# Placing edges into slots: products moved from VectorE to GpSimd, and keys read from PSUM

**Trace summary.** How to read it: one execution, slowest core, us unless ns; L and a number is a source line. 1 busy time by engine, 2 the same in 40 slices (tenths; PEclk the granted TensorE clock), 3 DMA queues, 4 the chain that set the end, 5 groups by cost and what they waited for, 6 DMA issues and landing times. The chain is left out here.

```text
span 8590.7 us, 563302 instructions
## 1 busy us (share of the span) xinstructions
PE 7389.3 (86%) x228719; PEld 6256.3 (73%) x228719; DVE 6537.0 (76%) x13043; ACT 4070.9 (47%) x9117; POOL 5531.3 (64%) x5698
## 2 busy tenths in 40 slices
PE   3757758799999999999999999499999999949794
PEld 3646658799999999999999999244454454449794
DVE  6889879988888888888988888444444444478787
ACT  1349969844444444444444444244444444424242
POOL 2510000088888888888888888477777777738384
PEclk9999965599999999999999999799999999979797
DMA  5300046699999999999999999333323333249495
GB/s 85 106 29 0 0 126 246 249 313 339 339 341 340 338 338 338 337 340 338 344 338 338 340 336 341 95 79 79 78 77 79 76 82 76 62 172 340 156 340 164
DMA packets 833483, 1832.18 MB, mean 213 GB/s; under 512 B 245310, under 2 KB 306774, under 8 KB 831838
## 3 DMA queue, kind: packets, MB, share of 16 engines
q1 hardware_dynamic: 752974, 1777.08, 58.5%
q0 software_dynamic: 59776, 46.03, 4.6%
q10 hardware_dynamic: 20624, 7.81, 0.5%
HBM read 1667.67 MB, written 157.79 MB: 212 GB/s over the span
## 5 line engine op out<-in xcount | busy, mean ns | idle before, releaser
L1493 PE MATMUL banks<-arena 128*128 128x48 bf16 x58800 | 2355.2, 184 | 3.9 <-issue 3.9
L1493 PEld LDWEIGHTS banks<-arena 128*128 128x128 fp8e4 x58800 | 2273.6, 95 | 2.7 <-issue 2.6
L1459 DVE TENSOR_TENSOR banks<-banks,wslot 128x384 f32<-128x384 f32 (+1 forms) x3600 | 1985.3, 569 | 341.6 <-PE banks L1493 304.4
L1393 POOL TENSOR_TENSOR arena<-arena 128x768 bf16<-128x768 f32 (+2 forms) x1200 | 1838.3, 1540 | 424.0 <-DVE arena L1463 415.4
L1325 ACT CAST arena<-banks 128x384 bf16<-128x384 f32 (+1 forms) x2400 | 1178.7, 493 | 1870.4 <-DVE banks L1459 1685.8
L1493 PE MATMUL banks<-xc,arena 128*128 128x48 bf16 x24500 | 1945.8, 184 | 62.3 <-DVEq L1472 14.9
L1493 PEld LDWEIGHTS banks<-xc,arena 128*128 128x128 fp8e4 x24500 | 1867.2, 95 | 164.7 <-issue 105.0
L1775 POOL DMA_INDIRECT f<-node_table,idx x1568 | 1554.8, 992 | 557.9 <-issue 466.6
L1463 DVE TENSOR_TENSOR arena<-banks,arena 128x384 f32<-128x384 f32 (+1 forms) x2400 | 1350.5, 574 | 94.5 <-ACT arena L1325 1.5
L1507 PE MATMUL banks<-arena 32*128 32x144 bf16 x80400 | 1375.0, 222 | 23.5 <-issue 15.7
L1507 PEld LDWEIGHTS banks<-arena 32*128 32x128 bf16 x80400 | 1261.6, 93 | 50.9 <-issue 20.0
(11 more groups left out here) (386 smaller groups left out, 13360.5 us busy)
## 6 DMA issues: line engine op xcount, KB each, us to landing
arena<-onehots SPq DMA_DIRECT2D x1200, 512.0 KB, 4.8
arena<-onehots SPq DMA_DIRECT2D x1500, 256.0 KB, 5.2
arena<-onehots SPq DMA_DIRECT2D x300, 576.0 KB, 5.8
arena<-onehots SPq DMA_DIRECT2D x300, 544.0 KB, 5.3
arena<-in_dst SPq DMA_DIRECT2D x195, 512.0 KB
arena<-onehots SPq DMA_DIRECT2D x300, 288.0 KB
onehots<-arena SPq DMA_DIRECT2D x100, 768.0 KB, 3.2
arena<-key_rows SPq DMA_DIRECT2D x196, 196.0 KB
```

The lines of the kernel that those rows point to most:

```text
L1393: nc.gpsimd.tensor_tensor(mp_low[b], mp_rest[b], mp_mid[b], ALU.subtract).then_inc(lo_done[b], 1)
L1459: nc.vector.tensor_tensor(bank, bank, w, ALU.mult).then_inc(m_done, 1)
L1493: m = nc.tensor.matmul(to, g_ring[b][:, i * P:(i + 1) * P], x_part, start=c == 0, stop=c == 2)
```

**Timings so far.**

| quantity | value |
|---|---|
| median of the runs shown | 8582.66 us |
| the profiled execution, its own time | 8592.49 us |
| its span, first to last instruction | 8590.7 us |
| busy share PE / DVE / ACT / POOL | 86% / 76% / 47% / 64% |
| placing: first to last start of the summing matmuls | 574.8 to 1125.3 us |

**Reference program.**

```python
def step(f, _):
    msg = f[src] * edge_weight[:, None]
    agg = jax.ops.segment_sum(msg, dst, num_segments=n)
    return ((1.0 - ALPHA) * agg + ALPHA * feat_0, None)
x = _layernorm(x + scan(step, x, length=10))
x = _layernorm(x + _L1_gnn_ref(...))   # edge MLP, mean over the target
x = _layernorm(x + _L2_gnn_ref(...))   # normalised by degrees
x = _layernorm(x + _L3_gnn_ref(...))   # graph convolution, batch norm
```

**Change tried.** GpSimd makes the products of slots 0 to 5 (VT = 6) in one instruction of 6 x 2 x 64 = 768 elements; ScalarE makes those of slots 6 and 7, four activations instead of eight. VectorE makes no products. `by_row` becomes f32 with the slots outermost, and is made from `iota` and a key in PSUM, as are the tiles: `src_tile` and `slot_row` now lie side by side in `slot_keys`, and ScalarE copies the 16 keys of a group to PSUM bank 2 + u, two groups ahead, after the tiles of the group that used the bank before. The two bf16 copies at the start go. The core of the diff:

```diff
-        src_tile = part(14604, NG * TILES).rearrange("p (g k) -> p g k", k=TILES)
-        slot_row = part(16172, NG * TILES).rearrange("p (g k) -> p g k", k=TILES)
+        slot_keys = part(14604, NG * 2 * TILES).rearrange("p (g c k) -> p g c k", c=2, k=TILES)
+        src_tile, slot_row = slot_keys[:, :, 0, :], slot_keys[:, :, 1, :]
...
+            VT = 6
-            by_row = [part(at, TILES * CAP, BF16).rearrange("p (n k) -> p n k", k=TILES) for at in (23244, 25804)]
+            by_row = [part(at, TILES * 2 * CAP).rearrange("p (k n) -> p k n", k=TILES) for at in (25804, 26316)]
+            keys_ps = [banks[:, 2 + u, 0:2 * TILES].rearrange("p (c k) -> p c k", c=2) for u in range(2)]
...
                 @block.scalar
+                    def show_keys(g, u):
+                        nc.scalar.copy(keys_ps[u], slot_keys[:, bass.ds(g, 1), :, :].rearrange("p a c k -> p (a c) k")).then_inc(keys_shown, 1)
+                    def make_values(g, u):
+                        act.wait_ge(summed, g + 1)
+                        nc.scalar.copy(value_now[:, u, :], slot_val[:, bass.ds(g, 1), VT:TILES, :]...).then_inc(value_picked, 1)
+                        act.wait_ge(value_picked, g + 1)
+                        act.wait_ge(row_hot, g + 1)
+                        for j in range(2 * (TILES - VT)):
+                            k, v = VT + j // 2, j % 2
+                            m = nc.scalar.activation(values[u][:, k, v, :], by_row[u][:, k, :], ACT.Copy, scale=value_now[:, u, j:j + 1])
+                        m.then_inc(valued_a, 1)
+                    for u in range(2):
+                        show_keys(u, u)
+                    with act.Fori(0, NG // 2 - 1) as t:
+                            make_values(g, u)
+                            act.wait_ge(tile_hot, g + 1)
+                            show_keys(g + 2, u)
...
+                @block.gpsimd
+                    def make_values(g, u):
+                        shape = [P, VT, 2, 2 * CAP]
+                        pool.wait_ge(summed, g + 1)
+                        pool.wait_ge(row_hot, g + 1)
+                        nc.gpsimd.tensor_tensor(values[u][:, 0:VT, :, :], by_row[u][:, 0:VT, :].unsqueeze(2).broadcast_to(shape),
+                                                slot_val[:, bass.ds(g, 1), 0:VT, :]....broadcast_to(shape),
+                                                ALU.mult).then_inc(valued, 1)
...
                 @block.vector
                     def make_rows(g, u):
+                        dve.wait_ge(keys_shown, g + 1)
                         dve.wait_ge(valued, g + 1)
                         dve.wait_ge(valued_a, g + 1)
-                        nc.vector.tensor_tensor(by_row[u], rows_rep, row_keys[:, bass.ds(g, 1), :].broadcast_to([P, 2 * CAP, TILES]), ALU.is_equal).then_inc(row_hot, 1)
+                        nc.vector.tensor_tensor(by_row[u], iota[:, 0:2 * CAP].unsqueeze(1).broadcast_to(shape),
+                                                keys_ps[u][:, 1, :].unsqueeze(2).broadcast_to(shape), ALU.is_equal).then_inc(row_hot, 1)
-                    def make_values(g, u):
-                        (512 products of slots 0 to 3)
                     def make_tiles(g, u):
                         nc.vector.tensor_tensor(by_tile[u], iota[:, 0:NSB]...,
-                                                src_tile[:, bass.ds(g, 1), :]...unsqueeze(2).broadcast_to(shape),
-                                                ALU.is_equal).then_inc(tile_hot, 1)
+                                                keys_ps[u][:, 0, :].unsqueeze(2).broadcast_to(shape), ALU.is_equal).then_inc(tile_hot, 1)
...
-                    nc.vector.tensor_copy(rows_rep, iota_b[:, 0:2 * CAP]...).then_inc(prepared, 1)
-                    nc.vector.tensor_copy(row_keys, slot_row).then_inc(prepared, 1)
                     def turn(g, u, more):
                         if more:
                             make_rows(g + 2, u)
                         add_slots(g, u)
                         if more:
-                            make_values(g + 2, u)
                             make_tiles(g + 2, u)
```

More of the change, by code:

```diff
@@ L909, in place_slots @@
             held, local = stage()
+            VT = 6
             slots = part(0, NGRP * QB4 * NSB)
             by_tile = [part(21660 + u * TILES * NSB, TILES * NSB).rearrange("p (k n) -> p k n", k=TILES) for u in range(2)]
-            by_row = [part(at, TILES * CAP, BF16).rearrange("p (n k) -> p n k", k=TILES) for at in (23244, 25804)]
[L913 to L916, removed]
+            by_row = [part(at, TILES * 2 * CAP).rearrange("p (k n) -> p k n", k=TILES) for at in (25804, 26316)]
+            value_now = part(28900, 4 * TILES).rearrange("p (u j) -> p u j", u=2)[:, :, 0:2 * (TILES - VT)]
+            keys_ps = [banks[:, 2 + u, 0:2 * TILES].rearrange("p (c k) -> p c k", c=2) for u in range(2)]
+            valued_a, value_picked, free_seen, rows_seen, keys_shown = (local(f"place_{n}") for n in ("valued_a", "value_picked", "free_seen", "rows_seen", "keys_shown"))
             values = [part(23756 + u * TILES * P, TILES * P).rearrange("p (k v n) -> p k v n", k=TILES, v=2) for u in range(2)]
@@ L922, in _ @@
                 def _(act):
-                    with act.Fori(0, NG // 2) as t:
+                    def show_keys(g, u):
+                        nc.scalar.copy(keys_ps[u], slot_keys[:, bass.ds(g, 1), :, :].rearrange("p a c k -> p (a c) k")).then_inc(keys_shown, 1)
+                    def make_values(g, u):
+                        act.wait_ge(summed, g + 1)
+                        act.sem_inc(free_seen, 1)
+                        nc.scalar.copy(value_now[:, u, :], slot_val[:, bass.ds(g, 1), VT:TILES, :].rearrange("p a k v -> p (a k v)")).then_inc(value_picked, 1)
+                        act.wait_ge(value_picked, g + 1)
+                        act.sem_inc(free_seen, 1)
+                        act.wait_ge(row_hot, g + 1)
+                        act.sem_inc(free_seen, 1)
+                        for j in range(2 * (TILES - VT)):
+                            k, v = VT + j // 2, j % 2
+                            m = nc.scalar.activation(values[u][:, k, v, :], by_row[u][:, k, :], ACT.Copy, scale=value_now[:, u, j:j + 1])
+                        m.then_inc(valued_a, 1)
@@ L924, in _ @@
+                    for u in range(2):
+                        show_keys(u, u)
+                    with act.Fori(0, NG // 2 - 1) as t:
                         for u in range(2):
                             g = t * 2 + u
-                            act.wait_ge(summed, g + 1)
+                            make_values(g, u)
+                            act.wait_ge(tile_hot, g + 1)
                             act.sem_inc(free_seen, 1)
-                            nc.scalar.copy(value_now[:, u, :], slot_val[:, bass.ds(g, 1), HALF:TILES, :].rearrange("p a k v -> p (a k v)")).then_inc(value_picked, 1)
@@ new lines, in _ @@
+                    for u in range(2):
+                        make_values(NG - 2 + u, u)
+                @block.gpsimd
+                def _(pool):
+                    def make_values(g, u):
+                        shape = [P, VT, 2, 2 * CAP]
+                        pool.wait_ge(summed, g + 1)
+                        pool.sem_inc(rows_seen, 1)
+                        pool.wait_ge(row_hot, g + 1)
+                        pool.sem_inc(rows_seen, 1)
+                        nc.gpsimd.tensor_tensor(values[u][:, 0:VT, :, :], by_row[u][:, 0:VT, :].unsqueeze(2).broadcast_to(shape),
+                                                slot_val[:, bass.ds(g, 1), 0:VT, :].rearrange("p a k v -> p (a k) v").unsqueeze(3).broadcast_to(shape),
+                                                ALU.mult).then_inc(valued, 1)
+                    with pool.Fori(0, NG // 2) as t:
+                        for u in range(2):
+                            make_values(t * 2 + u, u)
@@ L940, in make_rows @@
                     def make_rows(g, u):
+                        shape = [P, TILES, 2 * CAP]
+                        dve.wait_ge(keys_shown, g + 1)
                         dve.wait_ge(valued, g + 1)
                         dve.wait_ge(valued_a, g + 1)
-                        nc.vector.tensor_tensor(by_row[u], rows_rep, row_keys[:, bass.ds(g, 1), :].broadcast_to([P, 2 * CAP, TILES]), ALU.is_equal).then_inc(row_hot, 1)
-                    def make_values(g, u):
[L946 to L951, removed]
+                        nc.vector.tensor_tensor(by_row[u], iota[:, 0:2 * CAP].unsqueeze(1).broadcast_to(shape),
+                                                keys_ps[u][:, 1, :].unsqueeze(2).broadcast_to(shape), ALU.is_equal).then_inc(row_hot, 1)
                     def make_tiles(g, u):
@@ L956, in make_tiles @@
                         nc.vector.tensor_tensor(by_tile[u], iota[:, 0:NSB].unsqueeze(1).broadcast_to(shape),
```

(9 more changed lines are left out.)

**Effect.** Change in run time: -1.8%.

The median fell from 8581.92 us (four runs, 8576.82 to 8583.79) to 8421.19 us (four runs, 8419.82 to 8432.64), a ratio of 0.9819 (95% interval 0.9805 to 0.9833): 161 us less, against 146 forecast. The profiled execution's span fell by 160.0, from 8590.7 to 8430.7.

A forecast was written before the change was run, and what follows sets the result against it. ScalarE was taken to set the placing stage's pace at 2.81 us a group. At 2.06, the sums take 144.2 us less and the start 2.0 less: 8582.7 - 146 = 8436 us, range 8418 to 8505.

The forecast's parts named there:

- What bounds the kernel before: Placing stage: ScalarE sets the pace at 2.81 us a group; VectorE without stalls would need about 2.6, TensorE 2.02.
- Prices of the instructions: Placing, per group: GpSimd product 1.48 us, VectorE rows 0.69 and tiles 0.985, key copy 0.172, each ScalarE activation 0.302.
- ScalarE's loop: Placing, one value buffer through ScalarE's copy and four activations: 4.0 to 4.15 us for two groups, 2.00 to 2.08 each.
- TensorE at 2.04 and late next: Placing after the change: TensorE needs 2.04 us a group and is late next; pace taken as 2.06.
- VectorE's need: Placing after the change: VectorE needs 1.75 us a group, 1.87 with the register load, below TensorE's 2.04.
- The loop through one buffer at 3.85: Placing: sum 2.02, GpSimd's start 0.15, product 1.48, matmul start 0.2; 3.85 us for two groups, 1.93 each.
- The opening: Start of placing: three sums stay at 9.1 us, the clock not yet up; first rows to first sum 2.6.
- VectorE's rows: Rival in placing: rows at 1.07 us make VectorE the bound, 33 us lost, 8469; chance 0.25 together with rival 1.
- The clock: Rival in placing: clock falls to 1.2 GHz, 8620 us; chance 0.09 together with Rival 3 and GpSimd beyond 3.2 us.
- Rival 3: Placing: GpSimd and VectorE exclude each other, 3.55 us a group, 8728; chance 0.09 together with the clock and GpSimd beyond 3.2.
- The range: Whole kernel: 8418 us (2.00 a group and 3 us for the rest) to 8505 (rival 1 in full).
- rival 1: Placing: GpSimd's product costs up to 2.40 us through f32 output or broadcasts, 8499; chance 0.25 together with VectorE's rows.

The follow-up runs named there:

- scalar_relief: Kernel before, with only GpSimd making the products of slots 6 and 7 and ScalarE four activations instead of eight: 8619.57 us, ratio 1.0032 to the kernel before.
- vt4: Changed kernel with GpSimd making four slots' products and ScalarE four (eight activations): 8517.03 us, ratio 0.9923 to the kernel before.
- four_values: Changed kernel with four value buffers instead of two: 8400.05 us, ratio 0.979 to the kernel before; the changed kernel beside it on the same chip 8424.46.
- vt7: Changed kernel with GpSimd making seven slots' products and ScalarE one: 8439.79 us, ratio 0.9838 to the kernel before.
- swap_waits: Changed kernel with GpSimd waiting for the rows first, then for the sum: 8416.14 us, ratio 0.9804 to the kernel before.
- vt5: Changed kernel with GpSimd making five slots' products and ScalarE three (six activations): 8459.63 us, ratio 0.9861 to the kernel before.

**Why the prediction was right, and where it was off.**

- *What bounds the kernel before: ScalarE at 2.81.* Not tested alone. scalar_relief could not show it, since GpSimd's help met VectorE; vt4 shows that eight activations hold the stage also after VectorE is relieved. That both had to be relieved was in the prediction's numbers (2.81, and 2.6 for VectorE, which scalar_relief puts at 2.48).
- *Prices of the instructions.* Product, rows and tiles within 2%, the key copy within 6%. The activations were priced too high. Four of them take 1.07, not 1.30: they start 0.245 apart ((1.07 - 0.333) / 3), just below the 0.25 to 0.35 that the prediction allowed, where it had taken 0.302. Their input is f32 at a step of one element now, no longer bf16 at a step of eight; which of the two does it was not tried. So ScalarE's loop is 3.93 and has 0.06 of room. At 0.302 it would be 4.10 and last (an estimate from the same rows), so the price put at nothing decided which loop binds.
- *TensorE at 2.04 and late next.* Wrong. The 2.02 of one sum holds a last pass of 0.275, most of which lies beside the next group's first. Back to back a group takes 1.79. The opening's 48 passes, from which the prediction took only that there is no gap, ran partly at the lower clock and hid this. VectorE's need, forecast at 1.87, was right: with no wait its adds are 1.86 apart (808.27 and 810.13 in four_values), so TensorE is not even the busier of the two.
- *The loop through one buffer at 3.85.* The right loop, mis-sized: GpSimd reacts after 0.37, not 0.15, the value of VectorE that the prediction lent it; the way to TensorE is 0.13, not 0.2. It measures 3.99. This step, judged to have room, is the one that binds; vt7 lengthens it, swap_waits shortens it, and the time moves with it. That the forecast came so near is in part luck: a bound 0.25 too high on TensorE stood in for a ring 0.07 a group too low. 2.06 was forecast and 1.995 measured in the steady part, 0.065 x 192 = 12 us of the 15 by which the gain was larger.
- *The opening.* Three sums were to take 9.1 and took 7.7: 3.7, 2.2 and 1.8 (adds at 575.57, 577.77 and 579.56). The clock came up earlier after the stage's start than before, when the second sum still took 3.3 (adds at 578.65 and 581.98). From first rows to first sum it took 2.58 (571.68 - 569.10; forecast 2.6). With the 1.1 us by which the stage began earlier, which no term held, this is the rest of the 15.
- *Rivals.* GpSimd's f32 output and broadcasts cost nothing (1.472 against 1.477). VectorE's rows took 0.680, not the 1.07 of L949. The clock stayed at 1.00 once it had come up. Rival 3, the exclusion, is real: it was the PSUM keys that kept it away, and without them the sign turns, at 2.94 us a group instead of the 3.55 worked out.
- *The range.* Its ends do not come out of their own terms: 2.00 a group and 3 us for the rest give 8424, not 8418, and rival 1 in full gives 8499, not 8505. The measured 8421.19 lies just below the 8424 to 8453 that had the chance of 0.62, because the pace was just under 2.00.

Four value buffers beat both kernels: 8400, 24 us less than the change, bound by a ring over three groups.

**What to carry to other kernels.**

When two buffers hand work around between engines, add up the ring (work, reaction, work, reaction) and divide by the number of buffers before reading busy shares: a ring can bind with no engine full (here 96% at most, in vt7 91%). The ring may run through an engine's program order and over more groups than one, as in four_values; when one is cut, look for the next. Before moving elementwise work to GpSimd, look at what VectorE does beside it; if its instructions have two inputs in SBUF, first give them one in PSUM, or the help costs more than it brings. Take an engine's reaction time from rows of that engine. Take TensorE's pace from the shortest distance between the ends of two sums, not from the length of one sum, and not from a run without idle time, which can hide short waits.

**What the runs showed of the hardware.**

- VectorE with two SBUF inputs and a GpSimd tensor_tensor exclude each other over nearly the whole instruction; the wait is recorded inside the blocked one (1.47 to 2.12 and 0.68 to 1.95). With one of VectorE's inputs in PSUM neither grows.
- GpSimd's f32 product of both broadcast inputs is linear in these four runs: 1.042, 1.259, 1.472 and 1.688 us for 512, 640, 768 and 896 elements, 1.68 ns each and 0.18 fixed.
- Behind a sum, VectorE starts after 0.15, ScalarE 0.21, GpSimd 0.37 with two waits and 0.27 with one. The first pass of a sum starts 0.13 after GpSimd's product (kernel after) and 0.24 after ScalarE's activations (vt5).
- A run of TensorE without idle time can hold waits: 16 passes took 1.91 in four_values and 1.79 back to back in the kernel after.
- In the stage ahead (124 to 500 us) the granted clock was 1.00 in the trace of before and 0.50 in that of after, with the same median of 315 ns for its matmuls (L542) and nearly the same end. At the start of placing the two show how far the row of 1.00 can be trusted there. Before, 21 passes started in 4 us of unbroken work under 1.00; after, 20 did under 0.50. So the 1.00 in the trace of before does not show the 2.4 GHz level until the sums get shorter. Before is the first line, after the second:

```profile
576.00:580.00 4.00, 4.00 (x21) 4.00 (x20) 1.89 (x5) 2.41 (x9) 0.00 (x0) 1.00 0.00 0
572.00:576.00 4.00, 4.00 (x20) 4.00 (x20) 1.20 (x4) 0.82 (x5) 1.25 (x2) 0.50 0.00 0
```
